# Output projection in three rounded products, residual moved behind the remainders, second phase written out on the matrix engine

## The chip, the cores and the metric

One core of a Trainium2 chip. The time is that of one execution on the device in microseconds; the figure of a kernel is the median of its runs. Engines: PE (TensorE, matrix multiply), DVE (VectorE), ACT (ScalarE), POOL (GpSimd), SP (SyncE, which issues DMAs). Each has a queue of its own and works it off in the order written; they meet through semaphores.

## The reference

One transformer-like layer on x of shape (16, 1024, 256): attention in linear form with random features, residual and layer norm; then a block that attends over groups of 16 rows, residual and layer norm.

```
q, k, v = heads(x Wq'+bq), heads(x Wk'+bk), heads(x Wv'+bv)      # 16 heads of 16
qf = exp(q p' - |q|^2/2 - rowmax) + eps     kf = exp(k p' - |k|^2/2 - max) + eps
out = (qf (kf' v)) / (qf sum(kf))           # per head
x1  = layernorm(x + out Wo' + bo)
groups = mean of 16 rows of x1 (64 per sequence); sel = the 64 best groups (all of them here)
out_g  = softmax attention over sel, times Wo2
y   = layernorm(x1 + out_g spread over the rows of its group)
```

The change concerns the product `out Wo'` and the sum with the residual x + bo in front of the first layer norm.

## The kernel before

The 16,384 rows are worked in NC = 32 chunks of 512 rows; two chunks are one sequence. A first phase makes keys, values and the sums of each chunk. The second phase, from about 412 us on, is the function `step2(i, r)`, written once for each engine. Step c does the query side of chunk c (query_unit, bias, pairs, den and num of its first half) and finishes chunk d = c - 1 (den and num of its second half, y, the sum bz with the residual, the first norm); two chunks back it makes x1 and the group means. The second block of a sequence is spread over the steps as well: even steps hold f3, f4, f5 and the first two products f6 of one sequence, odd steps the other two f6, f1 and f2, and its second norm. Steps 0 to 6 and 31 are written out, steps 7 to 30 are a loop of four steps each.

What is needed to follow the steps:

- `y(d, n, a)` on PE (line 1382) multiplies the normalised attention output oT by wos, both fp32, in two halves n of two 128-row tiles; n = 0 stands ahead of `pairs(c, ..., 0)`, n = 1 between the two `pairs`. `pairs(.., 1)` also waits for the exponentials `bexp` (ACT, L615) of the first. The trace shows each fp32 product as two records.
- oT is made on POOL: `bscale(d, g)` (L398) and `bnorm(d, g)` (L404) for the two halves g, from parts that ACT evacuates (`bevac`, `bnewton`).
- `bz(d, par, n)` on DVE (L992) adds y to xr = x + bo, which `residual` makes on POOL (L380) in one of two buffers, by the parity of the chunk. `bstats` and `bmoments` follow, then on POOL `ln1` (a power and a product, L386, L388), then on ACT `x1_out` (L650).
- POOL's step c, before: bscale(0), attn_norm (even steps), bnorm(0), residual(c), bscale(1), bnorm(1), out_norm of four tiles (even), context (odd, L415, L420), ln2 (odd, L392), ln1, out_norm of the other four tiles (odd, L429).
- `x1_out` writes the buffer that `out_norm` reads, so it waits for a count of the semaphore f6o: `need(act, "f6o", stored_rows)`. For step c = 4i + r, even, that count is 4c - 20, and the odd step c - 1 brings it there.

Of the kernel before, what the change touches and what calls it, by code (L numbers as in the profile page):

```python
# [32 lines left out]
P = 128  # L33
# [20 lines left out]
def performer_kernel(nc, x, xt, wq, wk, wv, wvs, wo, proj, cols, rows, fq, fk, fv, fo, consts, out):  # L54
    ctx = ExitStack()
    with ctx:
# [3 lines left out]
        def sem(name):  # L60
# [71 lines left out]
        oT = sb("oT", [P, EH, CH])  # L132
# [8 lines left out]
        nrec = [vw[:, EH + g].rearrange("p h d -> p (h d)") for g in range(EH)]  # L141
        nsum = [wvsum[:, 1, :], sb("nsum1", [P, CH])[:]]
# [30 lines left out]
            bdd be bnd bnr bln brc brt bne bnm bru bna bot byr bz bst bve bve0 brs brs0 bx1 plr pld p2r p2d  # L173
# [175 lines left out]
        def _(pl):  # L349
# [50 lines left out]
            def bnorm(d, g):  # L400
                pl.wait_ge(s["bru"], 2 * d + g + 1)
                pl.wait_ge(s["bnm"], 2 * d + g + 1)
                need(pl, "byr", 2 * d)
                pl.tensor_tensor(oT[:, g, :], nrec[g], nsum[g], ALU.mult).then_inc(s["bot"], 1)  # L404

            def bnorm_last():
                pl.wait_ge(s["bru"], 2 * LAST + 1)
                pl.wait_ge(s["bna"], 1)
                pl.wait_ge(s["byr"], 2 * LAST)
                pl.tensor_tensor(oT[:, 0, :], nrec[0], rden[0], ALU.mult).then_inc(s["bot"], 1)  # L410
# [26 lines left out]
            def step2(i, r):  # L437
                k = Step(i, r)
                c = k.c
                if k.b:  # L440
                    bscale(c - 1, 0)
                if k.f3 is not None:
                    attn_norm(k.f3)
                if k.b:
                    bnorm(c - 1, 0)
                if k.a:
                    residual(2 * i + r // 2, r % 2, c)
                if k.b:
                    bscale(c - 1, 1)
                    bnorm(c - 1, 1)  # L450
                if k.ot is not None:
                    out_norm(k.xo, range(4, 8))
                if k.next_ctx is not None:
                    context(k.next_ctx)
                if k.f6 is not None:
                    ln2(k.f6)
                    ot_free(k.f6)
                if k.b:
                    ln1(c - 1)
                if k.f6 is not None:  # L460
                    out_norm(k.xf, range(0, 4))
# [5 lines left out]
            context(0)  # L467
            run_steps(pl, step2)
# [22 lines left out]
        def _(act):  # L491
# [147 lines left out]

            def bnewton(d, g):  # L640

                act.wait_ge(s["brt"], 2 * d + g + 1)
                act.activation(nrec[g], nrec[g], ACT.Identity, scale=-1.0, bias=twocol[:]).then_inc(s["bru"], 1)
# [9 lines left out]
            def step2(i, r):  # L653
# [27 lines left out]
                if k.p:  # L681
                    pl2(c - 2, par)
                if k.q:
                    query(k.n, k.npar, 0)
                if k.f3 is not None:
                    f4(k.f3)
                if k.q:
                    query(k.n, k.npar, 1)
                    squares(k.n)
# [18 lines left out]
            kcopy(0)  # L708
            run_steps(act, step2)
# [7 lines left out]
            bnewton(LAST, 1)  # L717
            x1_out(LAST - 1, X1[1], 0, 8 * (B - 2), [0, 1])
# [21 lines left out]
        def _(dve):  # L740
# [124 lines left out]
            def batch_sums():  # L865
                dve.wait_ge(s["fsc"], 1)
                dve.wait_ge(s["cxe"], NC)
                dve.tensor_tensor(csum[:], csum[:], fscale[:].unsqueeze(2).to_broadcast([P, NC, 4]),
                                  ALU.mult).then_inc(s["css"], 1)
                dve.wait_ge(s["css"], 1)  # L870
                cs2 = csum[:].rearrange("p (b k) q -> p b k q", k=CPB)
                dve.tensor_tensor(bsum[:], cs2[:, :, 0, :], cs2[:, :, 1, :], ALU.add).then_inc(s["cst"], 1)
                dve.wait_ge(s["cst"], 1)
                dve.wait_ge(s["svd"], 1)
                dve.scalar_tensor_tensor(bsum[:], svs[:], float(M), bsum[:], ALU.mult, ALU.add).then_inc(s["csd"], 1)

# [220 lines left out]
            dve.wait_ge(s["byr"], 2 * LAST)  # L1097
            dve.tensor_tensor(oT[:, 1, :], nrec[1], rden[1], ALU.mult).then_inc(s["xt2"], 1)
# [42 lines left out]
        def _(pe):  # L1141
# [229 lines left out]

            def y(d, n, a):

                if n == 0:
                    pe.wait_ge(s["bot"], 2 * d + 2)
# [4 lines left out]
                for t in range(2 * n, 2 * n + 2):  # L1380
                    for g in range(EH):
                        last = pe.matmul(bank[:, Y_BANK[n], (t % 2) * E:(t % 2 + 1) * E],  # L1382
                                         oT[:, g, t * P:(t + 1) * P], wos[:, g, :], start=g == 0, stop=g == EH - 1)
# [193 lines left out]
            run_steps(pe, step2)  # L1577
# [33 lines left out]
            pe.wait_ge(s["bot"], 2 * LAST + 1)  # L1611
            pe.wait_ge(s["xt2"], 1)
            for n in range(2):
                for t in range(2 * n, 2 * n + 2):
                    for g in range(EH):
                        last = pe.matmul(bank[:, END_Y[n], (t % 2) * E:(t % 2 + 1) * E],
                                         oT[:, g, t * P:(t + 1) * P], wos[:, g, :], start=g == 0, stop=g == EH - 1)
# [113 lines left out]
```

## Time and profile before

| | |
|---|---|
| median of 3 runs | 1188.17 us (1187.07 to 1188.38) |
| the profiled execution: its time | 1188.83 us |
| its span, first to last instruction | 1187.0 us |
| busy: PE, PE weight loads | 93%, 69% |
| busy: DVE, ACT, POOL | 71%, 67%, 41% |
| the chain that ended last, by engine | PE 69%, DVE 10%, ACT 10%, issue 7%, DMA 2%, POOL 1% |
| granted PE clock over the span | 0.989 |

Busy is the time in which an engine had an instruction at work, as a share of the span. Matmuls overlap, and their ends are modelled, so a busy PE isn't PE at its peak. The chain that ended last is followed back from the last instruction: at each step to what released it, or to the instruction before it on its engine. The granted clock is given as a share of the full 2.4 GHz. The program's time is 1.83 us longer than the span.

### The profile page before, as it was taken

How to read it: one execution, taken by the hardware profiler on the slowest of the kernel's cores; microseconds unless marked ns; L12 is line 12 of the kernel's file. 1: busy time of each engine (PE TensorE's matmuls, PEld its weight loads, DVE VectorE, ACT ScalarE, POOL GpSimd, SP SyncE). 2: the span in 40 equal slices, each digit the busy share in tenths (PEclk: the TensorE clock that was granted, in tenths of full speed). 3: DMA queues.
4: the chain of work that ended last, by engine and by line, in shares of the span. 5: the costliest groups of instructions: out<-in, count | busy, mean ns of one | idle time of the engine just before them, and what ended most of it. 6: DMA issues, size and time to landing. Idle time of an engine off the chain costs nothing.

```text
span 1187.0 us, 35215 instructions
## 1 busy us (share of the span) xinstructions
PE 1106.4 (93%) x14000; PEld 814.6 (69%) x14000; DVE 840.6 (71%) x1798; ACT 790.5 (67%) x1302; POOL 487.5 (41%) x498
## 2 busy tenths in 40 slices
PE   8899999999999988999999999999999999999984
PEld 7888888888888865656656655656656666665653
DVE  5677777767767645577768768678678678678775
ACT  5767777777677546676677677667667667667641
POOL 3211211212112015346456556556555555655622
PEclk9999999999999999999999999999999999999998
DMA  8343343343433431311431431331331332331112
GB/s 288 118 141 121 110 155 106 128 137 106 139 126 106 142 131 62 121 61 65 129 119 61 142 109 60 128 121 60 114 134 61 105 130 75 102 122 51 47 38 71
DMA packets 59150, 128.85 MB, mean 109 GB/s; under 512 B 4113, under 2 KB 45585, under 8 KB 50913
## 3 DMA queue, kind: packets, MB, share of 16 engines
q1 hardware_dynamic: 58176, 125.27, 31.3%
q0 software_dynamic: 784, 2.43, 0.6%
q8 instruction: 31, 0.51, 0.2%
q10 hardware_dynamic: 144, 0.52, 0.1%
q14 instruction: 15, 0.11, 0.0%
HBM read 73.68 MB, written 54.53 MB: 108 GB/s over the span
## 4 chain that ended last, share of the span: by engine, by line
PE 69%; DVE 10%; ACT 10%; issue 7%; DMA 2%; POOL 1%; ACTq 0%; SPq 0%; DVEq 0%; POOLq 0%
PE bank L1155 13%; PE bank L1353 10%; PE bank L1382 7%; PE bank L1231 5%; PE bank L1144 5%; PE bank L1343 5%; PE bank L1146 5%; PE bank L1145 5%; DVE stab L902 3%; ACT sq L528 2%; PE bank L1417 2%; DVE negc L763 2%; PE bank L1494 2%; PE bank L1218 2%; ACT vw L522 1%
## 5 line engine op out<-in xcount | busy, mean ns | idle before, releaser
L1155 PE MATMUL bank<-pbH,kq 64*128 64x256 f32 x2048 | 235.1, 299 | 37.4 <-DVE stab L902 19.6
L1155 PEld LDWEIGHTS bank<-pbH,kq 64*128 64x128 f32 x2048 | 172.0, 187 | 111.3 <-DVE stab L902 52.3
L615 ACT ACTIVATE e<-bank 128x1024 f32<-128x1024 f32 x128 | 124.1, 1021 | 121.6 <-PE bank L1347 121.6
L537 ACT ACTIVATE ef<-bank,negc 128x1024 f32<-128x1024 f32 x128 | 142.7, 1115 | 74.7 <-DVE negc L763 73.7
L902 DVE TENSOR_REDUCE stab<-bank 128x16 f32<-128x1024 f32 x128 | 152.9, 1217 | 32.4 <-PE bank L1155 31.4
L763 DVE TENSOR_REDUCE negc<-bank 128x1 f32<-128x1024 f32 x128 | 150.6, 1217 | 3.4 <-PE bank L1155 2.1
L1155 PE MATMUL bank<-pbN,kq 64*128 64x256 f32 x1024 | 145.0, 280 | 0.0
L369 POOL COPY xsum<-xsp 128x2 f32 (+1 forms) x31 | 5.7, 184 | 304.4 <-ACT xHL L509 304.4
L1382 PE MATMUL bank<-wos,oT 128*128 128x256 f32 x496 | 120.4, 386 | 0.0
L1382 PEld LDWEIGHTS bank<-wos,oT 128*128 128x128 f32 x496 | 90.6, 190 | 22.2 <-issue 11.6
L386 POOL TENSOR_TENSOR rstd<-rstd,mhalf 128x4 f32<-128x4 f32 x32 | 32.4, 1014 | 166.8 <-DVE rstd L964 166.8
L1155 PEld LDWEIGHTS bank<-pbN,kq 64*128 64x128 f32 x1024 | 97.9, 188 | 0.0
L839 DVE SCALAR_TENSOR_TENSOR kq<-bank,colsb,kq 128x512 fp32r<-128x512 f32 x64 | 48.0, 751 | 64.0 <-ACT kq L568 64.0
L568 ACT ACTIVATE kq<-bank,colsb 128x512 fp32r<-128x512 f32 x64 | 44.0, 688 | 52.3 <-PE bank L1146 52.3
L1144 PE MATMUL bank<-wvH,xHL 128*128 128x256 f32 x256 | 77.5, 303 | 0.0
L380 POOL TENSOR_TENSOR xr<-xs,bo 128x1024 f32<-128x1024 f32 x32 | 76.2, 2382 | 0.0
L992 DVE TENSOR_TENSOR ef<-xr,bank 128x512 f32<-128x512 f32 x64 | 43.8, 685 | 44.4 <-PE bank L1382 41.7
L370 POOL TENSOR_TENSOR xHL<-xs,xHL 128x1024 fp32r<-128x1024 f32 x31 | 73.7, 2378 | 0.1
L1145 PE MATMUL bank<-wvL,xHL 128*128 128x256 f32 x256 | 72.1, 282 | 0.0
L1146 PE MATMUL bank<-wvH,xHL 128*128 128x256 f32 x256 | 72.1, 282 | 0.0
L788 DVE TENSOR_TENSOR vw<-bank,vw 128x256 f32<-128x256 f32 x124 | 44.0, 417 | 39.5 <-ACT vw L522 39.5
L1231 PE MATMUL bank<-ef,vw 128*32 128x64 f32 x4096 | 66.4, 221 | 2.5 <-issue 2.5
(205 smaller groups left out, 2745.8 us busy)
## 6 DMA issues: line engine op xcount, KB each, us to landing
xsplit<-xHL SPq DMA_DIRECT2D x32, 1024.0 KB, 4.8
xHL<-xsplit SPq DMA_DIRECT2D x32, 1024.0 KB, 5.0
xs<-in_x SPq DMA_DIRECT2D x32, 512.0 KB, 6.0
xs<-in_xt SPq DMA_DIRECT2D x31, 512.0 KB, 5.6
out<-ef SPq DMA_DIRECT2D x15, 1024.0 KB, 7.8
bias_rows<-bhl SPq DMA_DIRECT2D x32, 128.0 KB, 1.7
bst<-bias_rows SPq DMA_DIRECT2D x128, 16.0 KB
out<-ef SPq DMA_DIRECT2D x2, 512.0 KB, 2.9
```

What stands on the lines that cost most here:

```text
L380: pl.tensor_tensor(xr[par][:], xs[par][:], bo2[:].unsqueeze(1).to_broadcast([P, T, E]), ALU.add).then_inc(s["axr"], 1)
L537: act.activation(ef[par][:, t, :].rearrange("p (g e f) -> p e g f", g=EH, e=2), bank[:, b:b + 2, :].rearrange("p e (g f) -> p e g f", g=EH ...
L615: act.activation(e2[g][:, 2 * jj:2 * jj + 2, :], bank[:, 2 * jj:2 * jj + 2, :], ACT.Exp).then_inc(s["be"], 1)
L763: dve.tensor_reduce(negc[par][:, t:t + 1], bank[:, b:b + 2, :].rearrange("p e f -> p (e f)"), AX, ALU.max, negate=True).then_inc(s["negd"], 1)
L902: dve.tensor_reduce(stab[:, t].rearrange("p (g w e h) -> p w e g h", w=2, e=2, h=4)[:, 0], bank[:, b:b + 2, :].rearrange("p e (g h m) -> p ...
L1144: pe.matmul(dst, wH, vH, start=start, stop=False)
L1145: pe.matmul(dst, wH, vL, start=False, stop=False)
L1146: return pe.matmul(dst, wL, vH, start=False, stop=stop)
L1155: last = pe.matmul(bank[:, b + e, cols_], k_[h_, g, rows_], p_[h_, :], start=n == 0, stop=n == 2)
L1231: last = pe.matmul(bank[32 * q:32 * q + 32, XB, (2 * g + i_) * M:(2 * g + i_ + 1) * M], vw[:, t, h, :], ef[1 - par][:, t, h * M:(h + 1) * ...
L1353: last = pe.matmul(bank[32 * j:32 * j + 32, bk, :], m[:, g, 32 * j:32 * j + 32], e2[g][:, j, :], start=True, stop=True)
L1382: last = pe.matmul(bank[:, Y_BANK[n], (t % 2) * E:(t % 2 + 1) * E], oT[:, g, t * P:(t + 1) * P], wos[:, g, :], start=g == 0, stop=g == EH - 1)
```

## The change

oT gives way to a rounded part oH and a remainder oL, and wos to woH and woL. y then sums, in each half g, the three products oH woH, oH woL and oL woH in the rounded type (fp32r), as the other projections do (`split3`). For that, `bnorm` writes its fp32 result over nsum, ACT rounds it (`bhigh`), and POOL subtracts (`blow`), both after the two `bnorm`. oH lies in the buffers of wk's parts, woH and woL in those of wv, which the second phase no longer reads. POOL's `residual` is called for chunk c + 1 at the end of its step c (for chunk 0 ahead of the steps), behind `blow` and `out_norm`, ahead of `context`; its waits are unchanged. PE's steps are written out one by one.

```
@@ residual and semaphores, buffers
-        oT = sb("oT", [P, EH, CH])
+        oL = sb("oL", [P, EH, CH], F32R)
+        oH = [t[:].rearrange("p g e -> p (g e)") for t in wsplit["wk"]]
+        woH, woL = wsplit["wv"]
@@ POOL
             def bnorm(d, g):
                 pl.wait_ge(s["bru"], 2 * d + g + 1)
                 pl.wait_ge(s["bnm"], 2 * d + g + 1)
-                need(pl, "byr", 2 * d)
-                pl.tensor_tensor(oT[:, g, :], nrec[g], nsum[g], ALU.mult).then_inc(s["bot"], 1)
+                pl.tensor_tensor(nsum[g], nrec[g], nsum[g], ALU.mult).then_inc(s["bot"], 1)
+
+            def blow(d, g):
+                pl.wait_ge(s["boh"], 2 * d + g + 1)
+                pl.tensor_tensor(oL[:, g, :], nsum[g], oH[g].bitcast(F32), ALU.subtract).then_inc(s["bol"], 1)
...
                 if k.b:
                     bnorm(c - 1, 0)
-                if k.a:
-                    residual(2 * i + r // 2, r % 2, c)
                 if k.b:
                     bscale(c - 1, 1)
                     bnorm(c - 1, 1)
+                    blow(c - 1, 0)
+                    blow(c - 1, 1)
                 if k.ot is not None:
                     out_norm(k.xo, range(4, 8))
+                if k.q:
+                    residual(k.ni, k.npar, k.n)
                 if k.next_ctx is not None:
                     context(k.next_ctx)
...
             context(0)
+            residual(0, 0, 0)
             run_steps(pl, step2)
@@ ACT
+            def bhigh(d, g):
+                act.wait_ge(s["bot"], 2 * d + g + 1)
+                need(act, "byr", 2 * d)
+                act.activation(oH[g], nsum[g], ACT.Identity).then_inc(s["boh"], 1)
...
                 if k.p:
                     pl2(c - 2, par)
+                if k.b:
+                    bhigh(d, 0)
                 if k.q:
                     query(k.n, k.npar, 0)
                 if k.f3 is not None:
                     f4(k.f3)
+                if k.b:
+                    bhigh(d, 1)
                 if k.q:
                     query(k.n, k.npar, 1)
                     squares(k.n)
...
+            act.wait_ge(s["vr"], 2 * NC)
+            act.activation(woH[:], wos[:], ACT.Identity).then_inc(s["wod"], 1)
             run_steps(act, step2)
...
+            bhigh(LAST, 0)
+            act.wait_ge(s["xt2"], 1)
+            act.activation(oH[1], nsum[1], ACT.Identity).then_inc(s["boh"], 1)
@@ DVE
+                dve.wait_ge(s["wod"], 1)
+                dve.tensor_tensor(woL[:], wos[:], woH[:].bitcast(F32), ALU.subtract).then_inc(s["woe"], 1)
...
-            dve.tensor_tensor(oT[:, 1, :], nrec[1], rden[1], ALU.mult).then_inc(s["xt2"], 1)
+            dve.tensor_tensor(nsum[1], nrec[1], rden[1], ALU.mult).then_inc(s["xt2"], 1)
+            dve.wait_ge(s["boh"], 2 * LAST + 2)
+            dve.tensor_tensor(oL[:, 1, :], nsum[1], oH[1].bitcast(F32), ALU.subtract).then_inc(s["bol"], 1)
@@ PE
+            def y_tile(bk, t):
+                dst = bank[:, bk, (t % 2) * E:(t % 2 + 1) * E]
+                for g in range(EH):
+                    last = split3(dst, oH[g][:, t * P:(t + 1) * P], oL[:, g, t * P:(t + 1) * P], woH[:, g, :],
+                                  woL[:, g, :], g == 0, g == EH - 1)
+                return last
...
-                    pe.wait_ge(s["bot"], 2 * d + 2)
+                    pe.wait_ge(s["bol"], 2 * d + 2)
...
-                    for g in range(EH):
-                        last = pe.matmul(bank[:, Y_BANK[n], (t % 2) * E:(t % 2 + 1) * E],
-                                         oT[:, g, t * P:(t + 1) * P], wos[:, g, :], start=g == 0, stop=g == EH - 1)
+                    last = y_tile(Y_BANK[n], t)
...
-            run_steps(pe, step2)
+            for c in range(NC):
+                step2((c - 3) // 4, (c - 3) % 4 + 3)
...
-            pe.wait_ge(s["bot"], 2 * LAST + 1)
-            pe.wait_ge(s["xt2"], 1)
+            pe.wait_ge(s["bol"], 2 * LAST + 2)
```

## Rows read from the trace of the kernel before

**Rows 1.** Chain that ended last, 548 to 575 us: start us, us, engine tile line.
```profile
554.18 2.18 POOL ef L429 x4
...
556.44 1.09 ACT ef L650 x2
...
561.16 0.61 ACT aT L599
```

**Rows 2.** Timeline of POOL from 862 us: start, us, engine line operation out<-in, [idle before <-releaser].
```profile
861.30 0.72 POOL L415 TENSOR_TENSOR ctxb<-ctxb,stage 128x256 f32<-128x256 f32 x1 [5.07 <-ACT stage L562]
862.21 0.61 POOL L420 TENSOR_TENSOR ctxb<-ctxb,svs 128x256 f32<-128x256 f32 x1 [0.18 <-POOL ctxb L415]
863.72 1.65 POOL L392 TENSOR_TENSOR rstd<-rstd,mhalf 128x8 f32<-128x8 f32 x1 [0.90 <-DVE rstd L964]
...
868.00 1.01 POOL L386 TENSOR_TENSOR rstd<-rstd,mhalf 128x4 f32<-128x4 f32 x1 [2.35 <-DVE rstd L964]
...
869.27 2.16 POOL L429 TENSOR_SCALAR ef<-ef,rstd,nmr 128x256 f32<-128x256 f32 x4
...
876.02 2.38 POOL L380 TENSOR_TENSOR xr<-xs,bo 128x1024 f32<-128x1024 f32 x1
...
879.78 1.28 POOL L404 TENSOR_TENSOR oT<-vw,nsum 128x512 f32<-128x512 f32 x1
```

**Rows 3.** Timeline of ACT from 862 us.
```profile
863.10 1.94 ACT L615 ACTIVATE e<-bank 128x1024 f32<-128x1024 f32 x2 [1.88 <-PE bank L1347]
...
871.46 1.09 ACT L650 ACTIVATE ef<-ef,nmr,rstd 128x256 f32<-128x256 f32 x2
...
878.95 0.69 ACT L568 ACTIVATE kq<-bank,colsb 128x512 fp32r<-128x512 f32 x1 [0.79 <-PE bank L1146]
...
880.89 0.69 ACT L568 ACTIVATE kq<-bank,colsb 128x512 fp32r<-128x512 f32 x1 [1.09 <-PE bank L1146]
...
885.82 1.94 ACT L615 ACTIVATE e<-bank 128x1024 f32<-128x1024 f32 x2 [2.47 <-PE bank L1347]
```

**Rows 4.** Timeline of PE from 860 us.
```profile
862.91 1.99 PE L1382 MATMUL bank<-wos,oT 128*128 128x256 f32 x8
...
865.84 0.51 PE L1343 MATMUL bank<-kq,pbH 32*128 32x512 f32 x4
...
881.79 1.99 PE L1382 MATMUL bank<-wos,oT 128*128 128x256 f32 x8
...
887.81 0.51 PE L1343 MATMUL bank<-kq,pbH 32*128 32x512 f32 x4
```

**Rows 5.** Timeline of DVE from 862 us.
```profile
864.94 0.69 DVE L992 TENSOR_TENSOR ef<-xr,bank 128x512 f32<-128x512 f32 x1 [1.30 <-PE bank L1382]
...
883.38 0.42 DVE L968 TENSOR_TENSOR og<-bank,og 64x256 fp32r<-64x256 f32 x1 [1.02 <-ACT og L608]
```

**Rows 6.** Timeline of PE in the first phase; eight matmuls of this form left out between.
```profile
420.18 0.28 PE L1145 MATMUL bank<-wvL,xHL 128*128 128x256 f32 x1
...
421.26 0.28 PE L1145 MATMUL bank<-wvL,xHL 128*128 128x256 f32 x1
```

**Rows 7.** Chain that ended last, whole span.
```profile
409.94 2.06 issue
...
637.88 1.93 PE bank L1382 x8
...
682.90 1.93 PE bank L1382 x8
...
727.92 1.93 PE bank L1382 x8
```

**Rows 8.** Timeline of PE at the end.
```profile
1144.56 3.69 PE L1616 MATMUL bank<-wos,oT 128*128 128x256 f32 x16 [2.08 <-DVE oT L1098]
```

**Rows 9.** Windows: stretch, length, busy us of PE, PEld, DVE, ACT, POOL; PEclk, DMA share, GB/s.
```profile
412.00:414.00 2.00, 2.00 (x22) 1.91 (x24) 0.77 (x3) 0.00 (x0) 0.00 (x0) 0.61 0.03 8
```

**Rows 10.** Windows at the end, PE alone: stretch, length, busy us, PEclk, DMA share, GB/s.
```profile
1142.00:1144.00 2.00, 0.48 (x3) 1.00 0.43 144
```

More of the change, by code:

```diff
@@ L172, in performer_kernel @@
             kcp kcs kcd k1r k1d k2d ncl css cst csd csr csa
-            bdd be bnd bnr bln brc brt bne bnm bru bna bot byr bz bst bve bve0 brs brs0 bx1 plr pld p2r p2d
+            bdd be bnd bnr bln brc brt bne bnm bru bna bot boh bol wod woe byr bz bst bve bve0 brs brs0 bx1 plr pld p2r p2d
             f1r f1q f1d f2r f2m f2s f2e f2t f2n f2a f3r f3d f4r f4d f5r f5d f5l f6r f6z f6st f6ve f6ve0 f6rs f6rs0 f6o gsum xt2 halfA halfB""".split()
@@ L408, in bnorm_last @@
                 pl.wait_ge(s["bna"], 1)
-                pl.wait_ge(s["byr"], 2 * LAST)
-                pl.tensor_tensor(oT[:, 0, :], nrec[0], rden[0], ALU.mult).then_inc(s["bot"], 1)
+                pl.tensor_tensor(nsum[0], nrec[0], rden[0], ALU.mult).then_inc(s["bot"], 1)
+                blow(LAST, 0)
             def context(b):
@@ L1096, in _ @@
             dve.wait_ge(s["bna"], 2)
-            dve.wait_ge(s["byr"], 2 * LAST)
-            dve.tensor_tensor(oT[:, 1, :], nrec[1], rden[1], ALU.mult).then_inc(s["xt2"], 1)
+            dve.tensor_tensor(nsum[1], nrec[1], rden[1], ALU.mult).then_inc(s["xt2"], 1)
+            dve.wait_ge(s["boh"], 2 * LAST + 2)
+            dve.tensor_tensor(oL[:, 1, :], nsum[1], oH[1].bitcast(F32), ALU.subtract).then_inc(s["bol"], 1)
             x1_rows(LAST - 1, 0)
@@ L1370, in num @@
                 strips(NB, ctxS, g).then_inc(s["bnr"], 1)
+            def y_tile(bk, t):
[4 more added lines that the diff above has]
+                return last
             def y(d, n, a):
                 if n == 0:
-                    pe.wait_ge(s["bot"], 2 * d + 2)
+                    if isinstance(d, int) and d == 0:
+                        pe.wait_ge(s["woe"], 1)
+                    pe.wait_ge(s["bol"], 2 * d + 2)
                     if a:
@@ L1610, in _ @@
             spare(14)
-            pe.wait_ge(s["bot"], 2 * LAST + 1)
-            pe.wait_ge(s["xt2"], 1)
+            pe.wait_ge(s["bol"], 2 * LAST + 2)
             for n in range(2):
                 for t in range(2 * n, 2 * n + 2):
-                    for g in range(EH):
-                        last = pe.matmul(bank[:, END_Y[n], (t % 2) * E:(t % 2 + 1) * E],
-                                         oT[:, g, t * P:(t + 1) * P], wos[:, g, :], start=g == 0, stop=g == EH - 1)
+                    last = y_tile(END_Y[n], t)
                 last.then_inc(s["byr"], 1)
```

## The prediction

> **What bounds the kernel now.** I read the engines' busy times first: the matrix engine (PE) is busy 93% of the span, so a matmul saved looks like time saved. The chain of waits over one pair of second-phase steps says otherwise. In each pair of steps (odd c, then even c) it does not run along PE alone. In the odd step it goes from the last half of y to DVE's residual sum bz, its statistics, then POOL: ln1 and the four tiles of out_norm (ef L429, ending at 556.36), then ACT's x1_out (556.44), and by ACT's full queue to aT (561.16), for which PE's transposes wait [rows 1]. One pair later in the trace the same hand-over has no gap left: POOL's out_norm runs 869.27 to 871.43 and ACT's x1_out starts at 871.46 [rows 2, 3]. x1_out overwrites the buffer that out_norm reads, so it waits for the semaphore f6o, whose count for an even c is reached by the out_norm of the step just before. So POOL's queue at the end of an odd step is on the path, although POOL is the idlest engine (41%).
>
> PE's own waits show which part of y counts. In an odd step the second half of y (862.91) lies ahead of pairs(1), which starts at 865.84, while the exponentials that it also needs end at 865.04 [rows 3, 4]: y is the later one. In an even step the exponentials end at 887.76 and pairs(1) starts at 887.81 [rows 3, 4]: ACT is the later one. The first half of y in an even step starts at 881.79 and takes 1.99, to 883.78; what follows it on PE waits for og, which DVE writes from 883.38 to 883.80 [rows 4, 5]: again y hides behind something else.
>
> **y in three rounded products.** A half of y goes from 8 matmul records (each fp32 product is two) to 12. The eight take 1.99 us [rows 4]. Rounded products of the same 128x256 form, in the first phase, start every (421.26 - 420.18)/9 = 0.12 us [rows 6]. Eleven spacings and one length of 0.28 make 1.60, so at most 0.39 is saved; a block's first product starts behind an exposed weight load, which I take as 0.09: 0.30 saved per half. In the odd steps both halves count: 0.6 for each of the 15 odd steps 3 to 31, 9.0 us. In the even steps I count none, for the two reasons above. Were every half on the path, it would be 32 x 0.6 = 19 us; that end goes into the range.
>
> **The remainders.** New per chunk: two roundings on ACT (128x512, 0.69 like the evacuation at 880.89) and two subtractions on POOL (1.28 each, as oT at 879.78), and y now waits for the last of these [rows 2, 3]. In the even step: without the residual's 2.38 ahead of it, bnorm(1) ends up to that much earlier than the 881.06 of the rows; I take 879.2, since its inputs come from ACT a little later than POOL is free. ACT's two roundings fall into its gaps of 0.79 and 1.09 ahead of the query evacuations at 878.95 and 880.89 [rows 3]. Then blow(0) runs 879.2 to 880.5 and blow(1) 880.5 to 881.8, just when PE reaches y (881.79 [rows 4]). Cost 0; if the pair came 1 us later, half of that would be hidden by the shorter y and 0.5 per even step would show, 15 x 0.5 = 7.5 us. A rounding that misses its gap would delay a query evacuation by at most 0.69 with the whole ACT queue behind it. I take 0, since both gaps exceed 0.69. In the odd steps PE comes to y later, behind f1, so there is more room.
>
> **The residual moved.** residual(c) used to stand in the middle of POOL's step c and waited for a bz of the step before, long done. residual(c+1) now stands at the end of step c and needs the same buffer that bz(c-1) reads in this very step, so it waits for the second half of that bz. Behind it in POOL's queue stand context, ln2, ln1 and out_norm, and for out_norm waits ACT. In the odd step of the rows, bz's second half runs from 864.94 to 865.63 [rows 5]. Before, context (861.30 to 862.82) and ln2 (from 863.72) were done by the end of bz, and ln1 could start at 868.00 [rows 2]. After it:
> 865.71 residual 2.38, to about 868.06; context, 861.30 to 862.82 in the rows, 1.52, to 869.56; ln2: 1.65 and its small product, which from ln1 (868.00 to 869.27, of which 1.01 is the power) I take as 0.26, to 871.45; ln1 1.27, to 872.7; out_norm 2.16, to 874.86 [rows 2].
> The end of out_norm goes from 871.43 to 874.86, 3.43 us. ACT's start has 0.03 of slack, and ACT runs without a pause from there to aT; so PE's transposes, the query products behind them and the rest of the even step move by as much. What hid residual's 2.38 before was POOL's slack in mid-step; that cover is gone. It repeats where out_norm of an odd step is followed by a step that waits for it and the odd step has a residual: c = 5, 7, ... 29, 13 times: 13 x 3.43 = 44.6 us. In an even step only ln1 stands behind it, and ln1 waits anyway for the statistics that follow bz, from 865.63 to 868.00 in the rows, 2.37, against residual's 2.38 and a hand-over: 0.1, with slack behind it: 0. Bounds for one passage: 0 if ACT's wait were for an earlier out_norm, 3.43 plus a clock fall (below) at the other end.
>
> **The loop written out.** Gained is at most what a jump back costs. Step pairs at 637.88 and 682.90 have a jump between them, those at 682.90 and 727.92 none: 45.02 and 45.02 [rows 7]. So 0. The bound on both sides is the one stop of this sort in the trace, 2.06 us at the end of the first phase's loop [rows 7]: six jumps would be 12.4 us gained, and one such stop in straight code 2.06 lost.
> The Trainium skill (Runtime: NRT & Kernel Launch, Instruction fetch mechanics) says that a taken branch to code outside the pages held makes the engine wait for a fetch. By that rule the written-out phase would gain at each of the six jumps; the trace disagrees for this loop, 45.02 with the jump and without.
>
> **Start and end.** In the first steps POOL's context also stands behind the residual; between 0 and one passage (3.4), I take 1.5. At the end y (3.69 us for 16 records [rows 8]) becomes 24 x 0.12 = 2.9 plus 0.1, but a rounding on ACT and a subtraction on DVE of 0.69 each [rows 3, 5] come before it, with hand-overs: +0.7 to +1.5, take 1.4. The two operations that split wo fall where ACT and DVE wait for the first biases: 0; on the path they would be 1.4.
>
> **The clock.** PE then idles in even steps ahead of the pooling products, which wait for x1_out, for most of the 3.43. After the stop of 2.06 us the granted clock was 0.61 in the next stretch, near the lower of its two levels (1.2 of 2.4 GHz); around another pause, at 1142 to 1144 with 0.48 busy of 2.00, it stayed at 1.00 [rows 7, 9, 10]. Three microseconds at 0.61 lose 1.2. Some falls land where ACT is late anyway; I take 0.3 per passage, 4 us, between 0 and 1.2 (15.6 us).
>
> **Sum**, against the profiled execution's own 1188.83 (span 1187.0 and 1.83 around it): + 44.6 - 9.0 + 1.5 + 1.4 + 4 = 1231.3. The median of the runs is 0.66 lower: 1231.
>
> **Rivals.**
> 1. The residual hides (the other side): context, ln2 and ln1 keep pace, because bz comes earlier or ACT has more slack than I see, so only y is left: 1188.2 - 9.0 + 1.5 + 1.4 = 1182; with all of y, 1172. It decides from the point where out_norm ends by 871.5 in the place of the rows, which leaves 0.1 of the 3.43. For it: POOL is busy only 41% of the span, and bz does come 0.6 earlier. Against it: all the even step behind bz comes earlier by the same 0.6, and the queue is in order. Chance 0.11.
> 2. Each even step falls to the lower clock: 1231 + 11.6 = 1243. For it the length of the new pause, against it the row at 1142. Chance 0.15.
> 3. The remainders are late as well and the residual is not: 1182 + 7.5 = 1189.5, no change. Chance 0.04.
> 4. The jumps do cost what the first loop's end shows: 12.4 off my sum, 1219. For it the 2.06, against it 45.02 twice. The page named above would have it so. Chance 0.06.
> 5. The change doesn't do what it says, as when rounded products of these operands run at another rate: 0.24 apart a half would take 2.9 instead of 1.99, so the odd steps alone would give 1231 + 9 + 15 x 1.8 = 1267. Chance 0.02.
> The forecast itself: 0.62.
>
> **How the numbers follow.** What a measurement of this kernel tells from no change is about 0.2%, 2.4 us. Slower: forecast, rivals 2, 4 and 5, 0.62 + 0.15 + 0.06 + 0.02 = 0.85, of which I take 0.01 for a passage that costs far less. Faster 0.11, same 0.05 with rival 3. Lower end of the range: residual alone delays (2.38 x 13 = 31), all of y gained (19), start and end 3: 1204. Upper: 3.43 + 1.2 per passage (60.2), y 9 off, start 3.4 and end 1.5: 1245, with 9 for falls of the clock elsewhere 1254. Outside lie rivals 1, 3, 5.
>
> **What would show it.** On POOL, xr (L380's successor) directly behind bz, and ctxb, rstd2 and out_norm behind it; ACT's x1_out of even steps idle about 3.4 us with POOL as releaser; pairs of steps of about 47.9 us (45.02 + 3.43 - 0.6) instead of 45.02; y's matmuls 0.12 apart; no idle PE ahead of y in odd steps. Wrong if the pair stays at or under 45, if x1_out doesn't wait for POOL, or if y waits for POOL's remainders.

## The result, and the profile after

The changed kernel takes 1234.39 us (median of 4, 1232.97 to 1236.68), the kernel before beside it 1188.28 (1187.07 to 1189.91): a ratio of 1.0389, 95% interval 1.0367 to 1.0411. It is slower, 3.4 us above the forecast of 1231. The profiled execution took 1235.5, its span 1233.7, 46.7 longer than before.

Two lines of the page: busy time, share and instructions of each engine (POOL had 41% before, PE 93%), and the chain that ended last, by engine.

```profile
PE 1097.3 (89%) x14256; PEld 820.2 (66%) x14256; DVE 881.4 (71%) x1800; ACT 826.7 (67%) x1367; POOL 566.2 (46%) x561
PE 44%; issue 15%; ACT 14%; POOL 13%; DVE 9%; DMA 3%; SPq 0%; ACTq 0%; POOLq 0%; DVEq 0%
```

POOL is still the idlest engine, and its share of the chain has gone from 1% to 13%. The chain of waits through one odd step of the changed kernel shows where (start, length, what), and answers to [rows 1]:

```profile
644.78 6.05 issue
650.87 2.38 POOL xr L382
653.25 0.71 POOL ctxb L420
654.14 0.61 POOL ctxb L425
654.75 1.61 POOL rstd L394
656.78 1.01 POOL rstd L388
658.06 2.15 POOL ef L434 x4
660.24 1.09 ACT ef L663 x2
...
665.01 0.49 ACT aT L607
665.64 0.41 PE bank L1440 x2
```

From 650.87 to 660.21 the chain is POOL's queue, one operation behind the other: residual, context, ln2, ln1, out_norm; then ACT's x1_out, aT, and PE. POOL's own view has the residual of this step and of the next odd one, 47.79 apart (before, a pair took 45.02 [rows 7]):

```profile
650.87 2.38 POOL L382 TENSOR_TENSOR xr<-xs,bo 128x1024 f32<-128x1024 f32 x1 [6.09 <-DVE ef L1016]
...
698.66 2.38 POOL L382 TENSOR_TENSOR xr<-xs,bo 128x1024 f32<-128x1024 f32 x1 [6.35 <-DVE ef L1016]
```

ACT, the same instruction as the 871.46 of [rows 3], first in the timeline (in brackets the idle time before it and what ended it), then summed from 480 to 1170 us (total, times, longest):

```profile
660.24 1.09 ACT L663 ACTIVATE ef<-ef,nmr,rstd 128x256 f32<-128x256 f32 x2 [3.48 <-POOL ef L434]
...
ACT ef L663 <- POOL ef L434: 45.3, 13, 3.6
```

Thirteen waits of 3.48. Nearly all the rest lies outside the pairs. The first product of step c waits for DVE's stab in both kernels; its start in steps 5 and 31, before (L1155) and after (L1180), tells how far the kernel has fallen behind:

```profile
532.86 0.39 PE L1155 MATMUL bank<-pbH,kq 64*128 64x256 f32 x2 [0.60 <-DVE stab L902]
...
1118.21 0.39 PE L1155 MATMUL bank<-pbH,kq 64*128 64x256 f32 x2 [0.61 <-DVE stab L902]
```

```profile
537.38 0.39 PE L1180 MATMUL bank<-pbH,kq 64*128 64x256 f32 x2 [0.60 <-DVE stab L926]
...
1159.56 0.38 PE L1180 MATMUL bank<-pbH,kq 64*128 64x256 f32 x2 [0.61 <-DVE stab L926]
```

4.52 us late by step 5, 41.35 by step 31, 46.7 at the end: 4.5 at the start, 36.8 in the thirteen pairs, 5.35 at the end. Twelve of the pairs take 47.8; the first, from step 5 to 7, takes 48.68: there, behind PE's pause of 1.91 ahead of the pooling products, the granted clock is 0.62 (566 to 570). From 600 to 1184 it is 1.00. So 0.9 of the 36.8 belong to the clock.

**The start.** In steps 1 and 2 PE waits for the remainders, for 1.98 (at 459.63; the trace calls it an issue, but POOL ends the second remainder at 459.52) and for 1.76:

```profile
480.63 0.39 PE L1169 MATMUL bank<-wvH,wkH 128*128 128x256 f32 x1 [1.76 <-POOL oL L409]
```

After it the granted clock is 0.62 (482 to 486). In the steady odd steps there is no such wait. The 4.52 are those of one execution each, and not all the change's. The changed kernel is 0.7 late already at the end of the first phase (the same product at 407.26 and 406.59), which the change leaves as it was. And in step 2 the kernel before waits for the bias rows' DMA, 0.69 in this execution and 2.47 in that of experiment 4, which does the old work on all engines and comes to step 5 later by 2.2.

**The end.** y of the last chunk waits 3.67 us for its remainder, and its 24 products then run at the lower of the two clock levels (1.2 of 2.4 GHz). PE's first product, then windows (stretch, length, PE busy and instructions, granted clock, DMA share, GB/s):

```profile
1189.14 0.58 PE L1169 MATMUL bank<-wvH,wkH 128*128 128x256 f32 x1 [3.67 <-DVE oL L1123]
```

```profile
1186.00:1188.00 2.00, 0.00 (x0) 1.00 0.96 323
1188.00:1190.00 2.00, 0.86 (x4) 0.56 0.60 202
1190.00:1192.00 2.00, 2.00 (x11) 0.50 0.00 0
1192.00:1194.00 2.00, 2.00 (x12) 0.50 0.00 0
```

The products stand 0.21 apart and end by 1194.42: 5.28 us where the prediction had 2.9. Before that, in step 31, PE waits 0.75 ahead of y (POOL ends the second remainder at 1170.11, y starts at 1170.21) and 1.28 for the bias rows' DMA; the kernel before has neither wait there.

### The profile page after: what moved, and what is told of

It reads as the page before. It is cut to its first block, busy times and chain, and to the rows that moved or that the text cites. A ratio compares the mean times of both kernels' runs of the same rounds, so it can differ in the third digit from the quotient of the medians.

```text
span 1233.7 us, 35634 instructions
## 1 busy us (share of the span) xinstructions
PE 1097.3 (89%) x14256; PEld 820.2 (66%) x14256; DVE 881.4 (71%) x1800; ACT 826.7 (67%) x1367; POOL 566.2 (46%) x561
## 3 DMA queue, kind: packets, MB, share of 16 engines
q0 software_dynamic: 784, 2.43, 0.6%
## 4 chain that ended last, share of the span: by engine, by line
PE 44%; issue 15%; ACT 14%; POOL 13%; DVE 9%; DMA 3%; SPq 0%; ACTq 0%; POOLq 0%; DVEq 0%
PE bank L1180 10%; PE bank L1378 5%; PE bank L1256 5%; PE bank L1169 5%; PE bank L1171 4%; PE bank L1170 4%; PE bank L1368 3%; POOL xr L382 3%; POOL ef L434 2%; ACT sq L536 2%; POOL oL L409 2%; DVE stab L926 2%; ACT ef L663 2%; POOL rstd L394 2%; ACT e L623 2%
## 5 line engine op out<-in xcount | busy, mean ns | idle before, releaser
L1180 PE MATMUL bank<-pbH,kq 64*128 64x256 f32 x2048 | 236.0, 300 | 52.6 <-DVE stab L926 33.9
L1180 PEld LDWEIGHTS bank<-pbH,kq 64*128 64x128 f32 x2048 | 172.7, 188 | 126.5 <-DVE stab L926 66.6
L1180 PE MATMUL bank<-pbN,kq 64*128 64x256 f32 x1024 | 145.3, 280 | 0.0
L663 ACT ACTIVATE ef<-ef,nmr,rstd 128x256 f32<-128x256 f32 x124 | 67.3, 590 | 47.4 <-POOL ef L434 45.3
L1180 PEld LDWEIGHTS bank<-pbN,kq 64*128 64x128 f32 x1024 | 98.2, 188 | 0.0
L1171 PE MATMUL bank<-wvH,oL 128*128 128x256 f32 x256 | 73.0, 285 | 0.0
L957 DVE SCALAR_TENSOR_TENSOR vw<-bank,ssum,vw 128x512 f32<-128x512 f32 x64 | 47.6, 744 | 28.5 <-ACT vw L640 28.5
L1378 PE MATMUL bank<-e,denS 128*32 128x512 f32 x504 | 68.0, 612 | 0.0
```

The source lines that it names most:

```text
L663: act.activation(dst[:, half * T + t, :], z[:, t, :], ACT.Identity, bias=nmr[:, t:t + 1], scale=rstd[:, t:t + 1]).then_inc(s["bx1"], 1)
L1171: return pe.matmul(dst, wL, vH, start=False, stop=stop)
L1180: last = pe.matmul(bank[:, b + e, cols_], k_[h_, g, rows_], p_[h_, :], start=n == 0, stop=n == 2)
L1378: last = pe.matmul(bank[32 * j:32 * j + 32, bk, :], m[:, g, 32 * j:32 * j + 32], e2[g][:, j, :], start=True, stop=True)
```

## The experiments

The theory: the whole price of a pair is that the next chunk's residual waits for this step's bz and holds POOL's queue ahead of out_norm (the queue theory). The rivals: the remainders are late; the clock falls; the straight code costs something.

**1. The residual back in mid-step.** In the changed kernel, POOL's step:

```
                 bnorm(c - 1, 0)
+            if k.a:
+                residual(2 * i + r // 2, r % 2, c)
             if k.b:
                 bscale(c - 1, 1)
...
-                if k.q:
-                    residual(k.ni, k.npar, k.n)
...
-            residual(0, 0, 0)
```

> The changed kernel with one part undone: residual(c) stands again in the middle of POOL's step, between bnorm(0) and bscale(1), and only for this step's chunk. Theory (queue): the cost of the change is residual's wait for bz with context, ln2, ln1 and out_norm behind it. Then x1_out of the even steps no longer waits for POOL, but the two remainders end about 2 us later in even steps (residual's 2.38 is ahead of them again), so y waits there and loses about 1.4 a step: a pair of steps of about 45.8 us, 1205 to 1212 in all. Rival (remainders): POOL's two added subtractions are what makes it late wherever residual stands: 1225 to 1240, with x1_out still waiting for POOL about 3 us a pair.

1205.31 (1205.18 to 1209.08), ratio 1.0141 [1.0121, 1.0161], pairs of 45.57. x1_out no longer waits; instead PE waits, in the 15 even steps, for the remainders behind the residual (its waits, 480 to 1180):

```profile
PE bank L1168 <- POOL oL L409: 25.9, 15, 1.8
```

29 of the 46 us come back by this one move, as the queue theory says. Of the 20.3 that its profiled execution is longer than the one before, 8.4 lie between steps 5 and 31: that is in the main the other wait that the prediction had weighed, remainders behind 2.38 us of residual, less what y saves. The other 11.9 lie at the start (5.9) and the end (6.0), which this move doesn't mend.

**2. This chunk's residual in the new place.** Same place in the queue, same work, but its buffer's last reader is the bz of the step before, long done:

```
-                if k.q:
-                    residual(k.ni, k.npar, k.n)
+                if k.a:
+                    residual(2 * i + r // 2, r % 2, c)
...
-            residual(0, 0, 0)
```

> The changed kernel with one argument changed: at its new place behind the remainders and out_norm POOL adds the residual of this step's chunk c, not of chunk c + 1, so the bz that it waits for is a step old; place, amount of work and all else stay. Theory (queue): only the wait cost; the pair of steps goes from 47.80 to 45.02 - 0.6 = 44.4 us, 13 pairs give back 44 us: 1187 to 1191 (the start and the end of the changed kernel stay). Rival (remainders): place and amount of POOL's work are the same, so 1225 or more. Rival (order): the residual ahead of context costs by its length, 2.38 a pair: 1215 to 1222.

1188.52 (1186.06 to 1189.31), ratio 1.0000 [0.9991, 1.0010]. Pairs, on POOL's first context operation:

```profile
681.94 0.73 POOL L420 TENSOR_TENSOR ctxb<-ctxb,stage 128x256 f32<-128x256 f32 x1 [0.24 <-ACT stage L569]
...
726.34 0.73 POOL L420 TENSOR_TENSOR ctxb<-ctxb,stage 128x256 f32<-128x256 f32 x1 [0.24 <-ACT stage L569]
```

44.40, and x1_out waits for POOL once in all, 0.3 us. The operation costs nothing there; its wait cost 3.4 per pair. Against 45.02, y's shorter products give 0.62 per pair (predicted 0.6). What 13 pairs gain, start (2.7 us late by step 5) and end (5.2) take back.

**3. The move alone, in the kernel before.**

```
-                if k.a:
-                    residual(2 * i + r // 2, r % 2, c)
...
                 out_norm(k.xo, range(4, 8))
+                if k.q:
+                    residual(k.ni, k.npar, k.n)
...
+            residual(0, 0, 0)
```

> The kernel before with the residual's move alone: residual(c + 1) at the end of POOL's step, ahead of context; y stays in fp32, no remainders, PE's loop stays. Theory (queue): 13 passages of 3.43 and 1 to 2 us at the start: pairs of 48.45 us, 1233 to 1237. Rival (remainders): 1187 to 1190, no change.

1245.53 (1241.5 to 1247.35), ratio 1.0473 [1.0443, 1.0504]: more than expected. ACT's wait is the one of the change, and most pairs are 48.4 to 48.7 (48.45 = 45.02 + 3.43 was expected):

```profile
ACT ef L651 <- POOL ef L429: 45.5, 13, 3.6
```

But four pairs are 49.6 to 50.0, as at 654, and there PE comes out of its pause at the lower clock:

```profile
600.00:660.00 60.00, 53.11 (x510) 1.00 0.28 97
660.00:720.00 60.00, 52.20 (x498) 0.97 0.24 79
666.00:670.00 4.00, 4.00 (x38) 0.57 0.11 37
```

So the fall that the prediction put at 0.3 per passage does occur, up to 1.6 in some passages of this kernel; in the changed kernel all pairs but the first keep 47.8. Why the same pause ends in a fall in one and not in the other isn't settled.

**4. The loop alone, in the kernel before.** PE's second phase is written out as in the change, and nothing else.

```
-            run_steps(pe, step2)
+            for c in range(NC):
+                step2((c - 3) // 4, (c - 3) % 4 + 3)
```

> The kernel before with PE's second phase written out and nothing else. Theory: the jumps cost nothing here and straight code none either: 1187 to 1190, the same. Rival (fetch): each of six jumps costs up to the 2.06 us seen at the first loop's end, so down to 1176; or the longer code stops as that one did, 1190 to 1200.

1189.97 (1186.06 to 1192.8), ratio 1.0010 [0.9997, 1.0023]; pairs of 45.03. Neither a gain nor a stop.

**5. The next chunk's residual behind ln2.** If only context and ln2 behind the residual matter, the residual may stand after them, ahead of ln1, where POOL waits for DVE anyway.

```
-                if k.q:
-                    residual(k.ni, k.npar, k.n)
                 if k.next_ctx is not None:
                     context(k.next_ctx)
                 if k.f6 is not None:
                     ln2(k.f6)
                     ot_free(k.f6)
+                if k.q:
+                    residual(k.ni, k.npar, k.n)
```

> The changed kernel with the next chunk's residual, waiting for the same bz as in the change, moved two places down POOL's queue: behind context and ln2, ahead of ln1. Theory (queue): the price is what stands behind the wait without needing it; context and ln2 are then done while POOL would wait, and ln1 waits for the statistics after bz about as long as the residual lasts, so 0.1 a pair remain of 3.43: pairs of 44.5 us, 1187 to 1193. Rival (length): residual's 2.38 after bz stay on the path wherever it stands: pairs of 46.8, 1215 to 1222.

A miss: 1209.93 (1205.68 to 1211.97), ratio 1.0169 [1.0140, 1.0197], pairs of 45.93, and x1_out still waits 20.8 us in its 13 times. POOL and then DVE of this kernel:

```profile
693.97 2.39 POOL L382 TENSOR_TENSOR xr<-xs,bo 128x1024 f32<-128x1024 f32 x1 [0.31 <-POOL nmr L396]
697.12 1.02 POOL L388 TENSOR_TENSOR rstd<-rstd,mhalf 128x4 f32<-128x4 f32 x1 [0.76 <-DVE rstd L988]
```

```profile
694.48 1.90 DVE L976 TENSOR_TENSOR mom<-bst 128x4 f32<-128x4 f32 x1
```

A DVE operation on 128x4 elements that took 0.17 in the kernel before takes 1.90 and ends when POOL's residual does (696.38 against 696.36). ln1 waits for the last of these small operations: the residual delays ln1 from another engine.

**6 and 7. The two ends.** From experiment 2. In 6, PE's filler products ahead of the last y are made longer, to hold the clock (`spare(14)` to `spare(26)`). In 7 the y of chunks 0, 1 and 31 goes back to fp32 products, which don't wait for a remainder:

```
+                    early = isinstance(d, int) and d < 2
-                    pe.wait_ge(s["bol"], 2 * d + 2)
+                    pe.wait_ge(s["bot" if early else "bol"], 2 * d + 2)
...
-                    last = y_tile(Y_BANK[n], t)
+                    last = (y_full if early else y_tile)(Y_BANK[n], t)
...
-            pe.wait_ge(s["bol"], 2 * LAST + 2)
+            pe.wait_ge(s["bot"], 2 * LAST + 1)
+            pe.wait_ge(s["xt2"], 1)
```

For chunk 31 rounding and remainder are left out in 7; on ACT, the evacuations of chunks 1 and 2 into the buffer that the old y reads get a wait for the remainders of the chunk before (not shown in the excerpt).

> The kernel of e2_residual_own_chunk with 26 instead of 14 unused matmuls ahead of the last y. Theory: of what the end of the changed kernel lost (about 5 us), half is the matrix engine's lower clock after its idle 3.67 us, at which 24 products take 5.3 instead of 2.9; with the idle time filled 1185 to 1187 (2.4 less than e2). Rival: the end is lost to the wait for the remainder alone and the clock falls at another place instead: 1188 to 1190.

> The kernel of e2_residual_own_chunk with y of chunks 0, 1 and 31 in the old fp32 products (no remainder is waited for there). Theory: the start gives back the two waits of 1.8 us for POOL's remainder, the end its 5 us, so the odd steps' 0.6 show at last: 1179 to 1184, faster than both kernels. Rival: the first steps wait for the bias rows' DMA anyway, so only the end: 1183 to 1185.

6: 1187.01 (1185.09 to 1188.99), ratio 0.9990 [0.9976, 1.0003], 1.5 below experiment 2. The last y's products stand 0.12 apart again, but the time is not told from no change. In its profiled execution the clock falls earlier instead, as the rival has it: shortly behind a wait of 1.58 for the bias rows' DMA, the second half of y in step 31 runs with its products 0.21 apart and a granted clock of 0.59 (1128 to 1131). 7: 1181.3 (1179.96 to 1182.39), ratio 0.9938 [0.9920, 0.9957], 7.2 below experiment 2. The remainders cost that much at the ends, where nothing covers them; in the profiled executions 4.3 of it lies ahead of step 5 and 3.1 behind step 31. At the end a pause of 2.10 remains, and half of the last y again runs at the lower clock (0.52 from 1135 to 1138), which it doesn't in the kernel before behind a pause of 2.08. This version beats the kernel before, by 0.6%.

**8 and 9. The loop back, with three products.** In 8 PE's steps of experiment 7, in 9 those of the changed kernel, are put back into `run_steps(pe, step2)`: the edit of 4 undone.

> The kernel of e7_own_chunk_fp32_ends with PE's second phase in its loop again. Theory: the same as e7 within 0.2%. Rival (fetch): straight code costs at the start what e4 hints at (1190 against 1187.6), so 2 us less than e7; or the jumps cost, up to 12 us more.

> The changed kernel with the matrix engine's second phase put back into its loop of four steps; nothing else differs, so this takes away the third part of the change alone. Theory that the longer loop body (64 instructions more than before, from the three products) no longer jumps free: stops of 4.4 to 4.6 us at each of five jumps, about 22 us and some for the clock after each stop: 1256 to 1263, against 1234.4 of the change. Rival, that the stops seen before belonged to the fp32 products ahead of the loop and not to its body: no stops, 1234.

8 is a miss: 1210.17 (1207.37 to 1211.6), ratio 1.0185 [1.0165, 1.0206], 28.9 above 7. 9: 1256.67 (1250.2 to 1261.71), ratio 1.0583 [1.0539, 1.0626], 22.3 above the changed kernel. Both stop at each of the five jumps back, with no engine to wait for; PE of 8, then the sums of waits of 8 and of 9:

```profile
666.20 0.48 PE L1175 MATMUL bank<-pbH,kq 64*128 64x256 f32 x2 [4.42 <-issue]
```

```profile
PE bank L1175 <- issue: 21.6, 5, 4.6
```

```profile
PE bank L1180 <- issue: 11.5, 5, 2.4
```

In 8 the products behind the stop run at the lower clock (0.50 from 760.6 to 764, behind the stop that ends at 760.59); a pair with a jump takes 49.2 to 50.7 instead of 44.41. In 9 the stops are half as long as expected (2.2 to 2.4), and with slower products behind them a pair with a jump takes about 3.4 more, 17 in all; the profiled execution, the shortest of the four, is 14.7 above that of the changed kernel. The median agrees with the expectation, its working doesn't: why a stop takes 4.4 in 8 and 2.3 in 9 isn't settled.

**10. A longer body with the old products.** The kernel before, PE's loop holding eight steps in three passages:

```
-            run_steps(pe, step2)
+            for c in range(0, 7):
+                step2((c - 3) // 4, (c - 3) % 4 + 3)
+            with pe.Fori(1, 4) as j:
+                for r in range(8):
+                    step2(2 * j - 1 + r // 4, r % 4 + 3)
+            for c in range(NC - 1, NC):
+                step2((c - 3) // 4, (c - 3) % 4 + 3)
```

> The kernel before, with the matrix engine's loop over chunks 7 to 30 holding eight steps in three passages instead of four steps in six; its products are as before. Theory that a body beyond some length is what stops the engine at its jump: two jumps with stops of some 4.5 us each, +9 us, and up to 4 more for the clock: 1197 to 1201. Rival, that the stops come from what y's products do and not from the length of the body: no stops, 1188, as with the loop written out (ratio 1.001).

1194.58 (1192.66 to 1198.97), ratio 1.0063 [1.0043, 1.0082]. Two stops at the two jumps, shorter than expected (2.6, not 4.5), and the pairs there take 47.66 and 48.57 instead of 45.02:

```profile
PE bank L1155 <- issue: 5.2, 2, 2.6
```

So no new product is needed for a stop: the body's length is enough. What is fetched for the stops shows in the profiles' DMA queue of the instructions (packets, MB, share), here of the kernel before, of 8 (the same in 9) and of 10:

```profile
q8 instruction: 31, 0.51, 0.2%
```

```profile
q8 instruction: 77, 1.26, 0.4%
```

```profile
q8 instruction: 68, 1.11, 0.4%
```

With five jumps that stop, 46 packets are added, 9 at each. Written out, without a stop, the phase takes 64 (experiment 4) and 66 (the changed kernel), 33 and 35 for 20 further steps of code. By this measure, an estimate, a body of four steps is about 7 packets; of the 37 that 10 adds, 7 are its four further steps, and 30 remain, 15 at each of two jumps with a body of about 13. So at each stop about a whole body is fetched again and something more. Fetching alone doesn't stop PE, as the written-out phase shows; fetching at a jump goes with a stop in each of the three kernels.

**11. A residual that is mostly copied.** Experiment 5, with three of four tiles copied:

```
-                pl.tensor_tensor(xr[par][:], xs[par][:], bo2[:].unsqueeze(1).to_broadcast([P, T, E]),
-                                 ALU.add).then_inc(s["axr"], 1)
+                pl.tensor_tensor(xr[par][:, 0, :], xs[par][:, 0, :], bo2[:], ALU.add)
+                pl.tensor_copy(xr[par][:, 1:T, :], xs[par][:, 1:T, :]).then_inc(s["axr"], 1)
```

> The kernel with the next chunk's residual behind context and ln2, where three of the four tiles of the residual are copied on POOL instead of added (bo is left out of them: one input from SBUF instead of two, the first tile is still added). Theory that DVE's small two-input operation waits for POOL's two-input one: the first moments operation (1.90 us, ending with the residual) falls to at most 0.7, x1_out's wait from 1.6 to 0.4 or less in the odd steps, pairs from 46.31 to 44.4 to 45.1, 1187 to 1196 in all. Rival, that any operation of POOL holds DVE's: the moments operation still ends with the copy, pairs at 46.3 and 1207 to 1212.

1193.64 (1192.12 to 1197.87), ratio 1.0044 [1.0025, 1.0063], pairs of 44.9 (45.93 in experiment 5): inside the time that my theory gave, for another reason. The copy is also shorter, 0.85 for three tiles. And a copy holds DVE as well (POOL, then DVE):

```profile
641.42 0.74 POOL L382 TENSOR_TENSOR xr<-xs,bo 128x256 f32<-128x256 f32 x1 [0.30 <-POOL nmr L396]
642.09 0.85 POOL L383 COPY xr<-xs 128x768 f32<-128x768 f32 x1
```

```profile
641.94 0.24 DVE L976 TENSOR_TENSOR mom<-bst 128x4 f32<-128x4 f32 x1
642.10 0.15 DVE L977 TENSOR_TENSOR mom<-bst 128x4 f32<-128x4 f32 x1
642.18 0.79 DVE L978 TENSOR_TENSOR nmean<-bst 128x4 f32<-128x4 f32 x1
```

The first ends with the added tile (642.18 against 642.16), L978 with the copy (642.97 against 642.94). That POOL's operation must have two inputs was wrong. (This kernel leaves bo out of three tiles, so it is not a version to set against the kernel before.)

**12. The loop with 64 instructions fewer.** Experiment 8, with one of y's three products left out:

```
-                    last = split3(dst, oH[g][:, t * P:(t + 1) * P], oL[:, g, t * P:(t + 1) * P], woH[:, g, :],
-                                  woL[:, g, :], g == 0, g == EH - 1)
+                    pe.matmul(dst, oH[g][:, t * P:(t + 1) * P], woH[:, g, :], start=g == 0, stop=False)
+                    last = pe.matmul(dst, oL[:, g, t * P:(t + 1) * P], woH[:, g, :], start=False, stop=g == EH - 1)
```

> The kernel of the run with fp32 ends and the matrix engine in its loop of four steps (1210.17, five stops of 4.3 to 4.6 us), with one of y's three products left out (high part of o by low part of wo): y then issues as many matmuls as in the kernel before, 64 instructions fewer in the body, the rounding and remainders stay. Theory that the body's length is what stops the engine at its jumps: no stops (none over 0.5 us), pairs of 44.2 to 44.4 throughout and 1178 to 1182. Rival, that rounded products or the new waits in the loop stop it: five stops again, pairs with a jump of 49 to 50, 1205 to 1211.

1167.31 (1165.39 to 1169.71), ratio 0.9837 [0.9814, 0.9859]. No stop is left, and the instruction queue is back at 31 packets, though the products are rounded and wait for remainders as in 8: the rival falls. The time is lower than expected, since I had given the missing product too little: pairs are 43.50, 0.90 below 44.40, about what eight products at 0.12 in an odd step come to (0.96). It computes less than the kernel before, so it is not a version to set against it. Four steps of this kernel, then of the changed one (windows; PE's instructions in brackets):

```profile
629.35:716.35 87.00, 79.91 (x816) 1.00 0.32 106
```

```profile
622.52:718.10 95.58, 84.02 (x845) 1.00 0.28 97
```

With the weight loads (812 and 844), a body of 1628 recorded instructions jumps back free, as that of the kernel before does (1630), and one of 1689, as experiment 9 puts into the loop, doesn't.

## Why the prediction was right, point by point

**Place and price of the wait: right.** Behind the end of bz (650.79) the prediction had the residual, context, ln2, ln1 and out_norm end after 2.43, 3.93, 5.82, 7.07 and 9.23 us; the trace has 2.46, 3.96, 5.85, 7.27 and 9.42. ACT waits 3.48 (predicted 3.43), in 13 steps (13). The pair takes 47.8 (47.9). Added up exactly, the terms of the prediction from 865.71 on give 874.95 and 3.52, not 874.86 and 3.43: 0.09 per passage were dropped, 1.2 us in all. And the rows at 862 lie seven pairs behind those at 554, not one; since the pairs are equal, nothing hangs on it. Experiment 2 takes away the wait alone and the whole price goes. The rival in which the residual hides needed POOL's idle 59%; a queue in order can't use idle time that lies elsewhere.

**y: right.** 0.62 per pair against 0.6 (experiment 2), and rounded products 0.12 apart. Nothing shows in even steps: from the first product of an even step to that of the next step it takes 21.95 before and 21.97 in experiment 2 (steps 8 to 9).

**The remainders in mid-phase: right, with no room to spare.** In an even step of the changed kernel blow(1) ends when y starts:

```profile
669.05 1.27 POOL L409 TENSOR_TENSOR oL<-nsum,wkL 128x512 fp32r<-128x512 f32 x1
```

```profile
670.37 0.38 PE L1169 MATMUL bank<-wvH,wkH 128*128 128x256 f32 x1
```

Experiment 1 shows what that costs when they are later: 1.7 of waiting in each even step, and 45.57 - 44.40 = 1.2 per pair.

**Start and end: mis-sized.** I had 1.5 and 1.4, less 0.6 of y in each: +0.9 and +0.8. Measured are +4.5, of which 0.7 was there ahead of the second phase's first step and up to 2 may be the bias rows' DMA, and +5.35. At the start I priced context behind the residual and forgot the wait of y for the remainders, which in steps 1 and 2 nothing covers (the prediction's own sign of being wrong, y waiting for POOL's remainders, came true there and in step 31); three small operations of DVE, held up by POOL (below), add 1.7 on the chain of step 2. At the end I counted the instructions ahead of y and left out that PE, with nothing to do for 3.67 us, would run all of y at half its clock: 2.4 of the 5.35. Most of what is left are the two waits of step 31, of which the one for the bias rows' DMA need not be the change's.

**The clock: mis-sized, and in another place.** I put 4 us into the even steps. There the fall came, behind the pause that I had named, but once in thirteen times, and cost 0.9; the other falls came at the start and the end. So the pairs took 36.8, clock included (35.9 and 0.9), where I had 36.8 and 4 of clock: 4 less; the ends took 8.2 more. That these two errors had opposite signs is why the sum missed by only 4.2: that part is luck.

**The loop: the term was right, its reason covers half of it.** Experiment 4 confirms 0 for the old products. (Six passages jump back five times, not six, so the bound of 12.4 should have been 10.3.) But I read the price of a jump from the old body and took it for the loop's in general, while another part of the same change lengthens that body. With three products the loop would have cost 22 us here and 29 in experiments 7 and 8. Written out, the phase costs nothing; it is what keeps y's products from costing this. The Trainium skill (Runtime: NRT & Kernel Launch, Instruction fetch mechanics) has a taken branch to code outside the pages held wait for a fetch. I set this rule against the equal pairs of [rows 7] and gave it 0.06. Experiments 8 to 10 agree with it, with stops of 2.2 to 4.6 us and code fetched again at each, and so does 12, whose shorter body is neither fetched again nor stopped. How much is held they don't settle. If the section's window of two pages is two of its blocks of 256 instructions, the body of 1628 should stop too, and it doesn't: here the measurement decides. By its figure of 2048 instructions for this engine both bodies of 1628 and 1689 would fit; only recorded instructions are counted here, so this can't be decided.

## What to carry to other kernels

Before an operation is moved in an in-order queue, ask of its wait, not of its length: what releases it in the new place, and which operations behind it does another engine need next? The same residual cost 3.4 us per pair with a late wait and nothing with an early one. Price the edits of one change together: a loop that jumps free today may not with the longer body that the other edit makes. And look at the first and last passages by themselves, where the work that covers a new dependency in the steady state is missing.

## What the hardware showed that was not expected

- **POOL holds small operations of DVE.** The same three DVE operations in an odd step of the kernel before and of the changed one:

```profile
642.02 0.17 DVE L952 TENSOR_TENSOR mom<-bst 128x4 f32<-128x4 f32 x1
...
642.17 0.16 DVE L954 TENSOR_TENSOR nmean<-bst 128x4 f32<-128x4 f32 x1
...
642.66 0.17 DVE L964 TENSOR_SCALAR rstd<-mom 128x4 f32<-128x4 f32 x1
```

```profile
652.26 1.01 DVE L976 TENSOR_TENSOR mom<-bst 128x4 f32<-128x4 f32 x1
...
653.27 0.70 DVE L978 TENSOR_TENSOR nmean<-bst 128x4 f32<-128x4 f32 x1
...
654.31 0.47 DVE L988 TENSOR_SCALAR rstd<-mom 128x4 f32<-128x4 f32 x1
```

  They end at 653.27, 653.97 and 654.78; POOL's residual and its two context operations end at 653.25, 653.96 and 654.75. Statistics (L1023, 1.41 in both kernels) run on beside the residual. In the steady state the 1.7 us are hidden behind POOL's own delay; in experiment 5 they are what is lost. The Trainium skill (SBUF — State Buffer, Who interferes with whom) says that a DVE instruction with two SBUF inputs contends with a GpSimd instruction that reads SBUF, that one in the fast two-port modes contends with GpSimd as well, and that whichever comes second is blocked for the whole of the other. The traces agree: operations of 0.17 take up to 1.90 us behind a sum (experiment 5) and 0.79 behind a copy (11), and end with POOL's. By this rule experiment 5 should have been expected to fail.
- **The length of PE's loop body.** 64 instructions more in four steps (61 of them recorded) turn a jump that costs nothing into a stop of 2.2 to 4.6 us, at which code is fetched again. Where between the two lengths the limit lies, and what sets the stop's length, isn't settled.
